# Two schedules of side work in a fused attention loop: where query maxima and the residual update stand among the score products

### What does this kernel compute?

```python
Q = _split_heads(query, H) * depth ** (-0.5)
k_mem, v_mem = jnp.split(memory, 2, axis=2)
K = _split_heads(k_mem, H)
V = _split_heads(v_mem, H)
logits = jnp.einsum('bhqd,bhkd->bhqk', Q, K) + b[0]
mask = seq_mask.astype(jnp.float32)[:, None, None, :]
logits = logits + -1e+30 * (1.0 - mask)
weights = jax.nn.softmax(logits, axis=-1)
out = jnp.einsum('bhqk,bhkd->bhqd', weights, V)
...
x = x + jnp.tanh(g_xattn[1]) * attention(layernorm(x), ctx, ...)
```

### What was edited?

In `interleaved`, the side work of `maxima(n + 1)` is started at chunk 0 of group n (before: at the end of chunk 12 of group n - 1). At chunk 0 the four scores are no longer alternated with side pieces; all five pieces of that chunk follow behind the scores. In all other chunks the pieces stand as before, 64 in all. The parts of `into_x` that stood at chunks 2, 3 and 4 now stand at chunks 2 (parts 0 to 3, of which 3 is empty) and 3 (parts 4 to 7): the residual update moves from chunk 3, head 1, to chunk 2, head 2, and the statistics from chunk 4 to chunk 3.

```diff
         def interleaved(maxima, scores, values, attended, turned_out, into_x, prepared):
 
-            parts = {(2, 0): 0, (2, 1): 1, (3, 1): 2, (4, 0): 4, (4, 1): 5, (4, 2): 6, (4, 3): 7}
-            side = maxima(1)
-            next(side)
+            side = iter(())
             for step in range(8 * NK + 1):
                 n, kc = divmod(step, NK)
+                if kc == 0:
+                    side = maxima(n + 1) if n < 7 else iter(())
+                    next(side, None)
                 left = (5, 5, 6)[kc % 3] if kc < NK - 1 else 0
                 if n < 8:
                     for hh in range(4):
                         scores(n, kc, hh)
-                        next(side, None)
-                        if n and (kc, hh) in parts:
-                            into_x(n - 1, parts[kc, hh])
-                    for _ in range(left - 4):
-                        next(side, None)
-                    if kc == NK - 1:
-                        side = maxima(n + 2) if n < 6 else iter(())
+                        if kc:
+                            next(side, None)
+                        if kc in (2, 3) and n:
+                            into_x(n - 1, 4 * (kc - 2) + hh)
+                    for _ in range(left - (4 if kc else 0)):
                         next(side, None)
                     if n == 7 and kc:
                         prepared(kc - 1)
```

### What did one profiled run look like?

The page is one execution under the profiler, slowest core; times in us unless marked ns, Lnnn a source line. Parts: engine busy times, 40 slices in busy tenths (PEclk is TensorE's granted clock), DMA queues, the critical chain, the costliest instruction groups (busy, mean ns, idle before and its releaser), DMA issues.

```text
span 1301.0 us, 19231 instructions
## 1 busy us (share of the span) xinstructions
PE 1165.7 (90%) x7062; PEld 854.6 (66%) x7062; DVE 527.4 (41%) x1281; ACT 463.5 (36%) x1067; POOL 481.1 (37%) x498
## 2 busy tenths in 40 slices
PE   4965999999977899999999999999948999999995
PEld 3755999999964444545545554434427988898885
DVE  5665222211117886766768667521061010001110
ACT  4111222221100355556655565663312333333331
POOL 1151111111103276855757576670002333333331
PEclk9855999999996799999999999999967999999998
DMA  6154778788841000000000000013006999999994
GB/s 212 65 166 168 296 290 296 282 301 316 311 160 48 1 1 1 1 17 1 1 2 17 1 1 17 10 40 134 1 1 214 308 314 293 324 312 311 286 298 121
DMA packets 48505, 193.10 MB, mean 148 GB/s; under 512 B 7931, under 2 KB 28797, under 8 KB 32413
## 3 DMA queue, kind: packets, MB, share of 16 engines
q1 hardware_dynamic: 35886, 170.93, 36.7%
q0 software_dynamic: 10464, 18.36, 6.0%
q10 hardware_dynamic: 2062, 2.60, 0.6%
HBM read 175.48 MB, written 16.38 MB: 147 GB/s over the span
## 4 chain that ended last, share of the span: by engine, by line
PE 65%; DMA 16%; DVE 9%; issue 5%; ACT 3%; POOL 1%; SPq 1%; POOLq 0%; ACTq 0%; DVEq 0%
PE PQ L413 17%; DMA out<-Z,SI 13%; PE PB L429 9%; PE PB L520 7%; PE PQ L505 7%; PE PB L489 5%; PE PQ L559 4%; PE PB L510 4%; PE PB L291 4%; DVE Z L924 3%; PE PQ L489 3%; DMA V<-in_ctx 1%; DMA Z<-xn,SI 1%; PE PQ L291 1%; DVE SM L606 1%
## 5 line engine op out<-in xcount | busy, mean ns | idle before, releaser
L413 PEld LDWEIGHTS PQ<-Z,WS 128*128 128x128 f32 x2720 | 325.1, 194 | 20.3 <-issue 14.2
L413 PE MATMUL PQ<-Z,WS 128*128 128x128 f32 x2720 | 330.7, 278 | 7.4 <-issue 6.2
L429 PE MATMUL PB<-WS,Z 128*128 128x256 f32 x992 | 234.3, 379 | 0.0
L924 DVE TENSOR_REDUCE Z<-PB 128x1 f32<-128x402 f32 x340 | 183.4, 568 | 79.3 <-PE PB L489 78.1
L429 PEld LDWEIGHTS PB<-WS,Z 128*128 128x128 f32 x992 | 179.1, 190 | 19.3
L505 PE MATMUL PQ<-QS,KS 128*128 128x512 f32 x416 | 173.5, 432 | 3.3 <-ACT Z L1136 2.0
L1074 ACT ACTIVATE Z<-PQ,WS 128x128 f32<-128x128 f32 x312 | 88.9, 368 | 198.3 <-PE PQ L413 182.8
L505 PEld LDWEIGHTS PQ<-QS,KS 128*128 128x128 f32 x416 | 77.0, 189 | 103.2 <-issue 67.6
L489 PE MATMUL PB<-KS,QS 128*128 128x402 f32 x340 | 132.2, 398 | 13.3 <-DVE Z L950 4.8
L1136 ACT ACTIVATE WS<-PQ 128x512 f32<-128x512 f32 x208 | 109.6, 604 | 83.7 <-PE PQ L505 83.7
L1136 ACT ACTIVATE Z<-PQ 128x512 f32<-128x512 f32 x208 | 109.8, 603 | 78.9 <-PE PQ L505 78.8
(11 more groups left out here) (240 smaller groups left out, 1205.0 us busy)
## 6 DMA issues: line engine op xcount, KB each, us to landing
WS<-in_w SPq DMA_DIRECT2D x62, 1024.0 KB, 5.1
WS<-in_w SPq DMA_DIRECT2D x23, 2048.0 KB, 8.1
WS<-in_w SPq DMA_DIRECT2D x39, 1028.0 KB
xn<-WS SPq DMA_DIRECT2D x32, 128.0 KB, 1.7
X<-in_x SPq DMA_DIRECT2D x4, 512.0 KB, 12.1
WS<-yd SPq DMA_DIRECT2D x4, 512.0 KB, 5.4
out<-X SPq DMA_DIRECT2D x4, 512.0 KB, 2.9
dep_d<-Z SPq DMA_DIRECT2D x13, 128.0 KB, 1.7
```

The costliest lines, as they stand in the source:

```text
L413: t = e.matmul(bank[:, j * P:j * P + P], w[:, k, o:o + P], FXT[i % 2][:, k * P:k * P + P], start=k == 0, stop=k == 1)
L429: t = e.matmul(y, FS[c % 4][:, j * P:j * P + P], w[:, 4 * n + j, :], start=n == 0 and j == 0, stop=n == 1 and j == 3)
L924: e.tensor_reduce(MP[j % 2][:, i:i + 1], PB[bank_of["pc", r]][:, 0:PIECE], AX.X, ALU.max).then_inc(v_pc, 1)
```

### How fast was the old version?

| what | value |
|---|---|
| time, median of 3 | 1302.82 us (1299.23 to 1303.15) |
| time of the profiled execution | 1302.82 us |
| its span in the trace | 1301.0 us |
| busy, share of the span | PE 90%, DVE 41%, ACT 36%, POOL 37% |
| PE score products, L505 | x416, mean 432 ns |
| ACT exponentials, L1136 | x416, mean 604 ns |
| DVE maxima reduces, L924 | x512, mean 568 ns |
| scores, first to last start | 438.3 to 877.0 us |
| PE busy, 658 to 713 us, one group | 52.80 of 55 us, granted clock 1.00 |
| DVE and ACT busy there | 38.73 and 31.29 us |

### What happened to the run time?

Run time went up by 0.81%.

The changed kernel took 1308.81 us, the kernel before in the same comparison 1297.92 us (medians of 8). Over all executions taken, more than these eight, the ratio is 1.0081, 95% interval 1.0053 to 1.0108, so about 10.5 us slower (0.0081 x 1298). The range of the prediction held it. The profiled execution of the changed kernel spans 1307.0 us, against 1301.0 us before. The starts of the products show why the difference of the medians is the better figure: from the first to the last chunk of scores the kernel before needs 438.7 us, the changed one 448.6 us, 9.9 us more, while the code ahead of the attention and behind it, which is the same, happened to take 4 us less in that one execution (the first score starts at 436.3 instead of 438.3 us, the rest after the last chunk takes 422.0 instead of 424.0).

The account below looks back on a forecast made before the run. The prediction took TensorE to set the attention stage's pace, with VectorE and ScalarE following closely. Its terms of 7 us, 7 us and 1.5 us summed to +15.5 us, less 2 us, for 1316 us, range 1306 to 1324.

Parts of the forecast that it names:

- TensorE sets the pace, and alternation hides the engines that follow: Attention stage: TensorE 9 tenths busy, VectorE and ScalarE 6 to 7; even alternation hides reduces of 0.57 us and exponentials of 0.60 us.
- The bunch costs 1.0 us at each of 7 boundaries, 7 us: Chunk 0: four scores alone, then five maxima products, take about 4.2 us instead of 3.2 us; net +1.0 us, 7 times.
- The earlier update and the statistics cost 7 + 1.5 us: Chunks 2 and 3: residual update delays chunk 3's last product, 1.2 us six times; statistics add 0.5 us net three times.
- Take off 2 us, since the others catch up: Deduction of 2 us from the summed +15.5 us, since a delayed TensorE lets the other engines catch up.
- The strongest other side: Queues absorb both bunches; removed query-copy waits and earlier update gain 2 to 4 us, near 1299 us; chance of faster 0.04.

### Why was the prediction right, and where a term of it was not?

The measured time lies in the predicted range, with the forecast direction. The main cause: at chunk 0 of each of the seven groups with side work, four scores and then five maxima products went to TensorE in two bunches instead of alternating, and TensorE, which sets the pace of the attention, ran into ScalarE's and VectorE's pace one after the other. With that part of the change made alone the attention was 8.2 us longer, of 9.9 us with both parts, and the kernel slower by a ratio of 1.0065 (1.0038 to 1.0093), of the 1.0081 (1.0053 to 1.0108) of the whole change. With only the finish of the previous group moved, the chunks it touches grew by 1.8 us, and the ratio of 1.0015 (0.9986 to 1.0045) can't be told from no change.

**"TensorE sets the pace, and alternation hides the engines that follow": right.** In the alternating chunks a score and a product go out every 0.42 us, while an exponential takes 0.60 us and a reduce 0.57 us (about 0.5 us apart when they follow each other). The three banks of each kind let the followers fall behind during four pairs and catch up beside the values. Bunched, one kind uses up its banks while the other engine is idle: VectorE's idle time ahead of chunk 0's first reduce is 4.90 us instead of 3.97 us, and then five reduces are wanted at once. One reading beside it was off: the page before has ScalarE at 5 to 6 tenths busy in the attention, not 6 to 7; nothing in the sum hangs on it.

**"The bunch costs 1.0 us at each of 7 boundaries, 7 us": right in size and in mechanism for six of them, too small for the first.** Measured 0.95 us in each of the six later groups and 2.55 us in the first, 8.25 us in all. In the first group ScalarE loads a table for 1.28 us ahead of its first exponential, the fourth score waits 1.12 us for it and the fifth product 0.77 us for VectorE, and TensorE's granted clock over that chunk was 0.50 instead of 0.65. With the five reduces of the bunch cut to 32 columns, the chunk fell from 6.36 to 5.67 us: 0.69 us are the fourth and fifth product's wait for VectorE. The rest, 0.26 us over the 5.41 us before, is the fourth score's wait for ScalarE, 0.47 us, less the wait for the query copy, 0.21 us, which is gone. The prediction named all three. Moving only the transpose cost 0.22 us, only the bunching 0.72 us. The Trainium skill says in "PSUM — Partial Sum Buffer", section "Engine vs sequencer instructions", that TensorE's matmuls start and complete in program order; the trace agrees, for the products stand issued behind the waiting fourth score although their banks are free (their start is 673.34, right behind the score at 673.00).

**"The earlier update and the statistics cost 7 + 1.5 us": the direction was right, the size was not.** This is the step that failed: measured 0.37 us instead of 1.2 us for the update in each of six groups, and for the statistics 0.53 us more at chunk 3 less 0.70 us given back at chunk 4, a gain of 0.2 us instead of a cost of 0.5 us, in three of them. Together 1.7 us in the changed kernel. Two readings were behind it; how much of the gap each makes is not shown. First, the update was priced at the 1.35 us that it took at chunk 3 in the kernel before. It takes 0.75 us at chunk 2. At chunk 3 GpSimd's additions of exponentials run beside it; at chunk 2 the last of them ends 0.2 us into it. With the additions of chunk 3 cut to 16 columns, and the update left at chunk 3, it took 0.77 us as well (and no chunk of groups 1 to 6 moved, so where it stood before its length cost nothing). So 0.6 us of the 1.35 us were a neighbour and not the operation. Second, the lateness of one product was carried to the end of the chunk although the update starts when the chunk's last product needs nothing more of VectorE: VectorE then works through the filled banks beside the values, and only the last two products of the next chunk come late, the last by a wait of 0.56 us where statistics follow.

**"Take off 2 us, since the others catch up": not seen.** No chunk behind chunk 0 got shorter in groups 1 to 6 but for the 0.70 us where the statistics had been. The loss was final there. The deduction made up for part of the oversized term, and an unforeseen 1.6 us in the first group (2.55 against 1.0 us) for more of it: the sum came out at 13.5 us for a measured 10.5 us. That the total came so close is in part luck: 8.5 of the 15.5 us that were added up stood in the term that measured 1.7 us, and the term of the bunch, right in mechanism, was the smaller one. The time before also came out 5 us lower in the comparison (1297.92 us) than the 1302.82 us that the forecast started from, so the measured 1308.81 us lies near the lower end of 1306 to 1324 us.

**The strongest other side, a gain of 2 to 4 us by the removed waits for the query copy: fell.** Those waits did shrink, from 3.0 to 1.8 us over six groups, but moving the transpose alone raised them to 4.5 us; in the bunch they shrink only since no product stands right behind the first score.

What stays open: what makes up the first group's total, which moved by 1.9 us between kernels that are the same there (61.76 and 63.63 us). It is the only group in which TensorE's granted clock is not 1.00: 0.92 before, 0.87 with the change. How much of its 2.6 us is the bunch's wait and how much the clock is not shown; the loss at its chunk 0 is clear in every kernel with the bunch and full reduces (2.3 to 2.6 us).

### What carries over to other kernels?

Where one engine feeds two slower followers through small rings of banks, alternate the two kinds of work: what mattered here is not the work in a stage but how many pieces of one kind stand in a row, against the number of banks plus what the follower finishes meanwhile. Move a side task by asking what TensorE does right behind it: ahead of a long stretch that needs none of the banks it is free, ahead of the next pieces it is not. And read an operation's duration together with its neighbours' rows before carrying it to another place.

### What did the runs show of the hardware beyond the forecast?

VectorE's update, an operation with two inputs in SBUF, took 1345 to 1355 ns in groups 1 to 6 wherever it stood among GpSimd's additions, and 752 to 784 ns where the last addition ended within 0.24 us of its start or the additions were cut to 16 columns. The full reduces, which read PSUM, took 567 to 568 ns on average throughout. The 128x4 subtraction that ends each split shows the same: 0.96 us at 663.47, with GpSimd busy, and 0.17 us at 652.02, with GpSimd idle. The rows of the kernel before, GpSimd's additions one by one:

```profile
663.13 1.27 POOL L1272 TENSOR_TENSOR WS<-WS 128x512 f32<-128x512 f32 x1
663.47 0.96 DVE L912 TENSOR_TENSOR AU<-Z,AU 128x4 fp32r<-128x4 f32 x1
...
683.88 1.29 POOL L1272 TENSOR_TENSOR WS<-WS 128x512 f32<-128x512 f32 x1 [2.51 <-ACT WS L1136]
684.37 1.35 DVE L955 SCALAR_TENSOR_TENSOR X<-Z,SM,X 128x512 f32<-128x512 f32 x1
685.13 1.72 POOL L1272 TENSOR_TENSOR WS<-WS 128x512 f32<-128x512 f32 x1
```

The subtraction ends 0.03 us behind the addition that was running when it began (664.43 and 664.40). The update ends 0.55 us behind the addition that it met (685.72 and 685.17), and the next addition, which began beside the update, took 1.72 us instead of the usual 1.28 us. The Trainium skill says in "SBUF — State Buffer", section "SBUF: two separate sides", that a VectorE operation with two SBUF inputs and a GpSimd operation take one pair of ports as an exclusive lock, for a whole instruction. These rows agree: the large update is lengthened by 0.6 us and the tiny subtraction by 0.8 us, each until shortly after the running addition had ended, and the addition behind the update by 0.44 us in turn: a wait and not a slower pace.
